# First group of a conditional attention kernel: other loads, weights transposed by output block, wv turned by VectorE and DMA

**Trace summary.** One profiled execution on the slowest core, in us unless ns is written; L12 is line 12 of the kernel. 1 busy time (PEld: TensorE's weight loads), 2 busy tenths in 40 slices (PEclk: granted clock), 3 DMA queues, 4 the chain that ended last, 5 costly groups with the idle time before them and its releaser, 6 DMA issues.

```text
span 463.9 us, 13610 instructions
## 1 busy us (share of the span) xinstructions
PE 443.4 (96%) x5860; PEld 350.5 (76%) x5860; DVE 281.2 (61%) x345; ACT 130.5 (28%) x209; POOL 128.8 (28%) x77
## 2 busy tenths in 40 slices
PE   6699988999999999999999999999999999999997
PEld 6377666878887788878787688887887788888875
DVE  2342878388744877288752876457762877457742
ACT  3412534132411541123411423124401423112400
POOL 3000453044400641034400543015600543015600
PEclk9899998999999999999999999999999999999999
DMA  7750035202442043502453034601444024300232
GB/s 187 251 132 0 16 80 140 55 4 68 116 143 54 13 112 110 142 7 47 111 150 70 3 83 124 162 12 31 108 142 97 4 65 131 81 4 1 69 116 90
DMA packets 39289, 38.63 MB, mean 83 GB/s; under 512 B 8962, under 2 KB 25410, under 8 KB 39234
## 3 DMA queue, kind: packets, MB, share of 16 engines
q1 hardware_dynamic: 36706, 36.16, 29.4%
q10 hardware_dynamic: 2400, 1.57, 1.4%
q0 software_dynamic: 128, 0.07, 0.1%
HBM read 13.66 MB, written 8.39 MB: 48 GB/s over the span
## 4 chain that ended last, share of the span: by engine, by line
PE 79%; SPq 7%; DVE 6%; DMA 3%; issue 3%; ACT 1%; DVEq 0%
PE work L685 49%; PE work L717 18%; PE score L742 5%; PE av L757 4%; PE score L665 3%; SPq L205 2%; SPq L187 1%; DMA w_sb<-in_L_cond_weights_dram 1%; DVE prob L485 1%; DMA probT<-probT 1%; SPq L195 1%; SPq L194 1%; DVE rowmax L492 1%; DVE QT L477 1%; DVE rowsum L496 1%
## 5 line engine op out<-in xcount | busy, mean ns | idle before, releaser
L288 POOL TENSOR_TENSOR prob<-prob,rowmax 128x1024 f32<-128x1024 f32 x32 | 61.6, 1926 | 267.4 <-DVE rowmax L492 267.4
L293 POOL TENSOR_TENSOR prob<-prob,rowinv 128x1024 f32<-128x1024 f32 x32 | 62.8, 1965 | 38.6 <-DVE rowinv L498 38.6
L317 ACT ACTIVATE KT<-work 128x512 f32<-128x512 f32 x32 | 19.1, 598 | 128.0 <-PE work L685 128.0
L685 PE MATMUL work<-x1T_h,wqT_l 128*128 128x512 f32 x128 | 52.7, 412 | 1.1 <-DVE QT L477 1.0
L685 PE MATMUL work<-wvT_h,x1T_l 128*128 128x512 f32 x128 | 51.0, 398 | 2.0 <-DVE woT_l L436 1.4
L685 PE MATMUL work<-x1T_h,wkT_l 128*128 128x512 f32 x128 | 51.7, 404 | 1.1 <-DVE QT L477 0.4
L485 DVE TENSOR_TENSOR prob<-score,mask 128x1024 f32<-128x1024 f32 x32 | 39.0, 1219 | 21.3 <-PE score L742 21.3
L685 PE MATMUL work<-x1T_l,wqT_h 128*128 128x512 f32 x128 | 50.7, 396 | 0.0
L685 PE MATMUL work<-x1T_h,wqT_h 128*128 128x512 f32 x128 | 50.3, 393 | 0.0
L685 PE MATMUL work<-x1T_h,wkT_h 128*128 128x512 f32 x128 | 50.0, 390 | 0.0
L685 PE MATMUL work<-x1T_l,wkT_h 128*128 128x512 f32 x128 | 49.9, 390 | 0.0
(11 more groups left out here) (69 smaller groups left out, 656.6 us busy)
## 6 DMA issues: line engine op xcount, KB each, us to landing
probT<-probT SPq DMA_DIRECT2D x64, 128.0 KB, 2.3
out_dram<-x SPq DMA_DIRECT2D x32, 256.0 KB, 2.0
x_sb<-in_x_dram SPq DMA_DIRECT2D x30, 256.0 KB, 4.3
x1T<-turned_x SPq DMA_DIRECT2D x112, 64.0 KB
prob<-in_L_cond_Wq_dram ACTq DMA_DIRECT2D x4, 256.0 KB, 4.7
prob<-in_L_cond_Wk_dram SPq DMA_DIRECT2D x1, 1024.0 KB, 5.3
x<-in_L_cond_Wv_dram SPq DMA_DIRECT2D x1, 1024.0 KB, 8.4
x<-in_L_cond_Wo_dram SPq DMA_DIRECT2D x1, 1024.0 KB, 11.5
```

What stands on the lines that cost most here:

```text
L288: nc.gpsimd.tensor_tensor(prob[:, c], prob[:, c], broadcast(rowmax, c), ALU.subtract).then_inc(shifted, 1)
L293: nc.gpsimd.tensor_tensor(prob[:, c], prob[:, c], broadcast(rowinv, c), ALU.mult).then_inc(normed, 1)
L317: return nc.scalar.activation(o, i, ACT.Copy)
L685: last = nc.tensor.matmul(bank, left[a](c), right[b](c), start=(n == 0), stop=(n == 3 * C - 1))
```

**Old kernel.**

| what | before |
|---|---|
| median time | 465.48 us |
| the profiled execution: time, span | 465.66 us, 463.9 us |
| TensorE busy | 443.4 us, 96% |
| TensorE busy in 0-12, 12-24, 24-36, 36-48, 48-60 us | 7.98, 8.09, 10.96, 11.02, 11.28 of 12 us |
| TensorE busy in 60-75 us, VectorE in the same | 11.28 and 11.10 of 15 us |
| TensorE busy in 75-129 us (group 1) | 53.95 of 54 us |
| TensorE waits late in the first group | 1.44 us for woT_l before v3, 2.03 us for probT before attend |
| first `attend` (line 757) starts | 74.79 us |
| granted clock in 12-24 us, in 24-75 us | 0.86, 1.00 |
| DMAs that move x1T of group 1 | 16, issued over 12.49 us from 55.16 us |

**Computes.**

```python
w = weights[conditions]                               # one 64x64 matrix for each sequence
x = x + einsum('bct,bcd->bdt', x, w)                  # mixes the tokens
q, k, v = x @ Wq.T, x @ Wk.T, x @ Wv.T                # 512x512 each, 16 heads of 32
q = q * min(cond, 4)
scores = where(causal, q @ k.T / sqrt(32), lowest)
x = x + (softmax(scores) @ v) @ Wo.T
```

**Modification.** In the prologue only block 0 of wq is loaded and transposed ahead of the first step. x, wq0 and the sequence matrices are spread over three issuing engines; the other blocks of wq are issued by ScalarE after the high part of block 0, and wv and wo after x of group 1. A fill of a weight is now one block of 128 outputs with all its inputs, and each projection of q and k follows directly behind the transposition of its own block. wv is turned by VectorE and moved by 16 DMAs through x1T. The first x1 is copied by ScalarE and VectorE in turn and transposed over the two `av` banks, and the first projection is made in two halves of 256 tokens. The first step of group 1 moves ahead of wk1. wk block 0 is no longer transposed before q0.

```diff
-    PROLOGUE = "wq0 wq1 wq2 wq3 t0 t1 t2 t3".split()
-    FIRST = ("wk0 q0 wk1 q1 wk2 q2 wk3 q3 wv0 k0 wv1 k1 wv2 k2 wv3 k3 wo0 v0 wo1 v1 wo2 v2 v3 wo3").split()
+    PROLOGUE = ["wq0"]
+    FIRST = "q0 wq1 q1 wq2 q2 wq3 q3 wk0 k0 wk1 k1 wk2 k2 wk3 k3 v0 wo0 v1 wo1 v2 wo2 v3 wo3".split()
...
             sp.dma_start(idx[:, :], idx_v).then_inc(idx_loaded, 16)
+            for h in range(2):
+                sp.dma_start(x_sb[h * HALF:(h + 1) * HALF, 0], x_v[0, h, :, 0]).then_inc(x0_loaded[0], 16)
             sp.wait_ge(idx_loaded, 16)
-            load_w(0, range(0, GB, 2), w0_loaded)
-            for h in range(2):
-                sp.dma_start(x_sb[h * HALF:(h + 1) * HALF, 1], x_v[0, h, :, 1]).then_inc(x0_loaded[1], 16)
-            sp.wait_ge(w0_loaded[GB - 1], 16)
+            load_w(0, W0_SP, w0_loaded)
+            sp.wait_ge(w0_loaded[W0_ACT[-1]], 16)
+            sp.wait_ge(w0_loaded[W0_POOL[-1]], 16)
...
+                if sec.first:
+                    sp.dma_start(raw["wv"], w_chunks["wv"]).then_inc(raw_loaded["wv"], 16)
+                    load_w(g + 1, W1_SP, [w_loaded] * GB)
+                    sp.dma_start(raw["wo"], w_chunks["wo"]).then_inc(raw_loaded["wo"], 16)
+                    move_wv()
+                    move_x1T(g + 1)
...
             def move_x1T(g):
+                if isinstance(g, int) and g == 1:
+                    sp.wait_ge(wv_low, C)
...
         @block.scalar
+            load_wq(0)
             for h in range(2):
-                act.dma_start(x_sb[h * HALF:(h + 1) * HALF, 0], x_v[0, h, :, 0]).then_inc(x0_loaded[0], 16)
+                act.dma_start(x_sb[h * HALF:(h + 1) * HALF, 1], x_v[0, h, :, 1]).then_inc(x0_loaded[1], 16)
+            act.wait_ge(idx_loaded, 16)
+            for b in W0_ACT:
+                load_one_w(act, 0, b, w0_loaded[b])
...
             def first_section(sec):
+                for j in range(1, C):
+                    weight_high(sec, "wq", j)
+                weight_high(sec, "wk", 0)
+                k_copy(sec, 0)
...
+                weight_high(sec, "wk", 2)
+                k_copy(sec, 2)
+                for c in range(C):
+                    wv_hi(c)
+                weight_high(sec, "wk", 3)
+                k_copy(sec, 3)
...
         @block.vector
             def first_section(sec):
+                q_scale(sec, 0)
+                weight_low(sec, "wq", 1)
+                q_scale(sec, 1)
+                weight_low(sec, "wq", 2)
+                q_scale(sec, 2)
+                turn_wv(0)
+                turn_wv(1)
+                weight_low(sec, "wq", 3)
+                turn_wv(2)
+                turn_wv(3)
+                q_scale(sec, 3)
+                add_eye(1)
+                weight_low(sec, "wk", 0)
+                turn_x1(1, 1, 0)
+                turn_x1(1, 1, 1)
+                weight_low(sec, "wk", 1)
+                turn_x1(1, 1, 2)
+                turn_x1(1, 1, 3)
+                weight_low(sec, "wk", 2)
                 for c in range(C):
-                    weight_low(sec, "wk", c)
-                    q_scale(sec, c)
...
+                    wv_lo(c)
+                weight_low(sec, "wk", 3)
                 mask_scores(0, 0)
...
         @block.tensor
-                    last = nc.tensor.transpose(bank[:, c * P:(c + 1) * P], raw[k][:, c, j * P:(j + 1) * P], ident[:, :])
+                    last = nc.tensor.transpose(bank[:, c * P:(c + 1) * P], raw[k][:, j, c * P:(c + 1) * P], ident[:, :])
...
+            def first_q(sec):
+
+                bank = start_fill(sec, "q0")
+                pe.wait_ge(emptied[prologue.bank("wq0")], prologue.filled("wq0"))
+                for half in range(2):
+                    pe.wait_ge(x1T_low, 2 * half + 2)
+                    t = slice(half * 256, (half + 1) * 256)
+                    for j in range(C):
+                        for w, xT in ((wT_l, x1T_h), (wT_h, x1T_l), (wT_h, x1T_h)):
+                            last = nc.tensor.matmul(bank[:, t], w["wq"][:, j, 0:P], xT[:, j, t],
+                                                    start=(j == 0 and w is wT_l),
+                                                    stop=(j == C - 1 and w is wT_h and xT is x1T_h))
+                last.then_inc(full[sec.bank("q0")], 1)
...
             def project_T(sec, kind, c):
                 k = "w" + kind
+                if sec.first:
+
+                    pe.wait_ge(emptied[sec.bank(f"{k}{c}")], sec.filled(f"{k}{c}"))
...
             def first_section(sec):
-                for c in range(C):
-                    transpose_weight(sec, "wk", c)
+                first_q(sec)
+                for c in range(1, C):
+                    transpose_weight(sec, "wq", c)
                     project_T(sec, "q", c)
-                transpose_weight(sec, "wv", 0)
-
-                pe.wait_ge(emptied[sec.bank("wk3")], sec.filled("wk3"))
+                transpose_weight(sec, "wk", 0)
                 project_T(sec, "k", 0)
-                transpose_weight(sec, "wv", 1)
+                first_layer(1)
+                transpose_weight(sec, "wk", 1)
                 project_T(sec, "k", 1)
-                transpose_weight(sec, "wv", 2)
+                transpose_weight(sec, "wk", 2)
+                project_T(sec, "k", 2)
                 scores(sec, 0)
-                project_T(sec, "k", 2)
-                transpose_weight(sec, "wv", 3)
-                first_layer(1)
+                transpose_weight(sec, "wk", 3)
                 project_T(sec, "k", 3)
-                transpose_weight(sec, "wo", 0)
-                pe.wait_ge(emptied[sec.bank("wv3")], sec.filled("wv3"))
+                pe.wait_ge(wv_low, C)
                 project_v(sec, 0)
                 scores(sec, 1)
+                transpose_weight(sec, "wo", 0)
+                project_v(sec, 1)
                 transpose_weight(sec, "wo", 1)
-                project_v(sec, 1)
+                project_v(sec, 2)
                 transpose_weight(sec, "wo", 2)
-                project_v(sec, 2)
                 project_v(sec, 3)
                 transpose_weight(sec, "wo", 3)
```

More of the change, by code:

```diff
@@ L33, in cond_attention_kernel @@
     assert S == HALF and TOK == 512 and D == 512 and G >= 3 and (G - 2) % GENS == 0
-    PROLOGUE = "wq0 wq1 wq2 wq3 t0 t1 t2 t3".split()
-    FIRST = ("wk0 q0 wk1 q1 wk2 q2 wk3 q3 wv0 k0 wv1 k1 wv2 k2 wv3 k3 wo0 v0 wo1 v1 wo2 v2 v3 wo3").split()
+    PROLOGUE = ["wq0"]
+    FIRST = "q0 wq1 q1 wq2 q2 wq3 q3 wk0 k0 wk1 k1 wk2 k2 wk3 k3 v0 wo0 v1 wo1 v2 wo2 v3 wo3".split()
     STEADY = "q0 k0 q1 k1 q2 k2 q3 k3 v0 v1 v2 v3 o0 o1 o2 o3".split()
     EPILOGUE = "o0 o1 o2 o3".split()
-    HIGHS = [f for f in PROLOGUE + FIRST if f[0] in "wt"]
+    HIGHS = [f for f in PROLOGUE + FIRST if f[0] == "w"]
+    W0_SP, W0_ACT, W0_POOL = (0, 1, 2), (3, 4, 5), (6, 7)
+    W1_SP, W1_POOL = (0, 1, 2, 3), (4, 5, 6, 7)
     class Section:
@@ L139, in cond_attention_kernel @@
         x0_loaded = [sem(f"x0_loaded{a}") for a in range(2)]
+        w1_loaded = {b: sem(f"w1_loaded{b}") for b in W1_POOL}
+        wv_turned = sem("wv_turned")
+        wv_moved = sem("wv_moved")
+        wv_high = sem("wv_high")
+        wv_low = sem("wv_low")
+        x1_0_copied = sem("x1_0_copied")
+        x1_0_full = sem("x1_0_full")
         x_loaded = sem("x_loaded")
@@ L178, in cond_attention_kernel, with load_one_w @@
         raw_loaded["wv"] = y_moved
+        def load_one_w(engine, g, b, loaded):
+            a, h, m = b // 4, b // 2 % 2, b % 2
+            s = engine.value_load(idx[0:1, bass.ds(g * GB + b, 1)], min_val=0, max_val=NCOND - 1)
+            engine.dma_start(w_sb[h * HALF:(h + 1) * HALF, a, m, :],
+                             cond_w[bass.ds(s, 1)].rearrange("o c d -> (o c) d")).then_inc(loaded, 16)
+        turned_wv = V[:].rearrange("q p d -> q (p d)").rearrange("q (j c b) -> q j c b", c=C, b=B32)
         block = ctx.enter_context(nc.Block())
@@ L192, in load_w, with move_turned @@
                 for b in batches:
[L193 to L202, removed]
+                    load_one_w(sp, g, b, loaded[b])
+            def move_turned(turned, moved):
                 for k in range(R):
@@ L205, in move_x1T, with move_wv @@
                         sp.dma_start(x1T[k * B32:(k + 1) * B32, :, i * P:(i + 1) * P],
-                                     turned_x1[i * B32:(i + 1) * B32, k:R * C:R, :, :].rearrange("q c p b -> q c (p b)")
-                                     ).then_inc(x1T_moved, 16)
+                                     turned[i * B32:(i + 1) * B32, k:R * C:R, :, :].rearrange("q c p b -> q c (p b)")
+                                     ).then_inc(moved, 16)
+            def move_x1T(g):
+                sp.wait_ge(x1_turned, g * PAIRS).then_inc(moving, 1)
+                if isinstance(g, int) and g == 1:
+                    sp.wait_ge(wv_low, C)
+                else:
+                    sp.wait_ge(x1T_low, g * C)
+                move_turned(turned_x1, x1T_moved)
+            def move_wv():
```

(137 more changed lines are left out.)

28 lines of the change are left out of this document (7 added, 21 removed).

**Outcome.** New time over old: 1.0182, so slower.

The changed kernel takes 471.97 us (median of 4 runs, 470.8 to 477.62) against 465.0 us (463.1 to 466.33) for the kernel before on the same chip: ratio 1.0182 with a 95% interval of 1.0113 to 1.025. It is slower by 1.8% by this ratio; the two medians lie 7.0 us, 1.5%, apart, well inside the interval. The span of the profiled execution went from 463.9 to 470.7 us.

What follows compares the result with a forecast made beforehand. TensorE, with no gap to give from about 79 us, was taken as the bound, so only the first group counts: -5 + 6 + 0.7 + 3 - 3.5, about +1 us, giving 466.5 us, range 460 to 472 us.

Steps and rivals of the forecast that it cites:

- q0 ends 5 us earlier: Start of the first group: earlier landing of the sequence matrices, halved first q and shared copies end q0 about 5 us earlier.
- a landing near 10 us: Loads at the start: with 0.75 MB of wq out of the way, the sequence matrices land near 10 us instead of 13.14.
- Each of six blocks waits 1.0 us more: q1 to k2: each product waits about 1.35 us for high and low parts instead of 0.35; 6 us in all.
- VectorE's turns of wv cost q3 0.7 us: Ahead of wq3's low part: two turns of wv on VectorE add 0.7 us.
- the split of wv costs k3 3 us: Before k3: VectorE first makes four low parts of wv, each like 0.81 us; some 3 us more.
- k3 starts 4 to 5 us later: Middle of the first group: gain at the start and added waits together start k3 4 to 5 us later than before.
- Some 3.5 us is given back at the end: End of first group: fewer or moved wv transpositions, waits of 1.44 and 2.03 us mostly absorbed by slack; some 3.5 us.
- The way to the other side: First group: loads land near 8 us, shorter VectorE chain to attend hides middle waits; 459 us; faster by over 1%: 0.22.

**Why the prediction was wrong: the waits were priced, the border to group 1 was not.**

The main cause of the measured time: in the changed kernel each weight block of q and k is transposed directly ahead of the product that uses it, and TensorE stands idle while ScalarE makes the high part (0.60 us) and VectorE the low part (0.69 us). The seven waits, from q1 (the product for the second block of q) to k3 (the last block of k), last 11.5 us together. With the transpositions put one fill ahead and the rest of the change kept, the ratio to the kernel before fell from 1.0182 to 1.0018; with nothing but seven such waits (10.1 us together) added to the kernel before, it rose to 1.0171. So such waits are enough for the loss, and without them nothing of it is left beyond 0.2%.

The forecast was 466.5 us, about no change, from a sum of -5 + 6 + 0.7 + 3 - 3.5 us. The measured time, 471.97 us, is 5.5 us above it. Point by point:

- *q0 ends 5 us earlier through the smaller loads, the shared copies and the halved q0.* In the two traces it ended 3.8 us earlier. The first step of group 0 began at 11.53 us instead of 13.84; a landing near 10 us was forecast, and the last sequence matrix landed at 10.78 us by the chain of waits. The direction was right, and the size is open by more than the 1.2 us that are missing: in this trace the first step ran at a granted clock of 0.50 and took 3.55 us, while in three further kernels with the same start (wv's splits moved; the parts of x1T moved forward; shorter row reductions) it ran at 1.00 and took 1.95 us, and q0 ended at 20.00, 19.42 and 19.59 us instead of 21.39.
- *Each of six blocks waits 1.0 us more, VectorE's turns of wv cost q3 0.7 us, the split of wv costs k3 3 us, and k3 starts 4 to 5 us later.* The rows show 1.41 to 1.46 us of waiting for five blocks, 2.13 us for q3 and 2.23 us for k3, and k3 started 5.55 us later, 57.95 us against 52.40. The stretch from q0 to k3 grew by 9.37 us where the terms made 9.7. The reading of the handover was right. The turns of wv were sized right, 0.72 us. The split of wv was not: with the splits of wv moved to where both engines sat idle, the wait of k3 fell from 2.23 to 1.41 us, so it was worth 0.82 us. k3's own handover of 1.41 us, which the sum did not list, made up for much of that.
- *Some 3.5 us is given back at the end, because the attention chain had slack.* This is the step that failed. Between k3 and attend (the product of the probabilities with v) the kernel did gain 2.34 us, nearly all from waits: the one of 1.44 us went, and the one of 2.03 us became 1.37 us, now for ScalarE's copy of v. But what was gained there was lost again behind it. After attend TensorE waited for the low parts of x1T, group 1's transposed input (0.29, 1.54 and 1.34 us), and then ran at half clock twice as long as before, so that the stretch from this attend to the second one was 4.64 us longer. The sum had no term for that. The balance is a loss of 2.3 us instead of a gain of 3.5 us: 5.8 us off, of which 4.6 us is the border that was left out and 1.2 us the gain that was put too high.

The waits meant, before:

```profile
69.30 0.50 PE L685 MATMUL work<-wvT_h,x1T_l 128*128 128x512 f32 x1 [1.44 <-DVE woT_l L436]
...
74.79 1.72 PE L757 MATMUL av<-probT,V 64*32 64x64 f32 x128 [2.03 <-DMA probT<-probT]
```

and the one left after:

```profile
78.00 1.55 PE L852 MATMUL av<-probT,V 64*32 64x64 f32 x128 [1.37 <-ACT V L352]
```

The two waits of the kernel before were taken for slack that would take up a late TensorE. They were not: VectorE's mask, maximum and sum begin only when TensorE's scores are there, so when TensorE comes late they come late too. With the splits' waits added to the kernel before, both of these waits stayed as long, 1.4 and 2.0 us. In the changed kernel VectorE began its last three low parts of x1T 5.27 us later than before, where k3 was 5.55 us late; first the row before, then the row after:

```profile
76.36 3.53 DVE L469 TENSOR_TENSOR x1T_l<-x1T,x1T_h 128x512 fp32r<-128x512 f32 x3
```

```profile
81.63 3.53 DVE L538 TENSOR_TENSOR x1T_l<-x1T,x1T_h 128x512 fp32r<-128x512 f32 x3
```

The way to the other side, that the waits of the middle hide in time TensorE loses anyway, with 459 us, did not happen for the same reason; it also put the landing of the loads near 8 us, which was 10.78 us.

The clock at the border to group 1, in the table by stage (stretch, length, TensorE's busy time, granted clock, DMA share, GB/s), first the kernel before:

```profile
75.00:76.00 1.00, 1.00 (x116) 0.82 0.80 260
76.00:79.00 3.00, 3.00 (x41) 0.50 0.94 248
79.00:80.00 1.00, 0.95 (x4) 0.97 0.29 59
```

and the changed kernel:

```profile
82.00:83.00 1.00, 0.69 (x3) 1.00 0.28 46
83.00:84.00 1.00, 0.27 (x2) 0.70 0.04 12
84.00:90.00 6.00, 5.39 (x13) 0.50 0.00 0
90.00:91.00 1.00, 1.00 (x6) 0.88 0.00 0
```

A granted clock of 0.50 is 1.2 GHz, 1.00 is 2.4 GHz. Before, TensorE had stood idle 2.03 us ahead of attend and then ran 3 us at 0.50; after, it had stood idle four times from 76.6 to 84.6 us (1.37, 0.29, 1.54 and 1.34 us) and ran at 0.50 until past 90 us, with products 0.43 us apart instead of 0.23. By the spacing of the products that cost some 1.6 us before and some 2.6 us after; the clock was already down during the last 1.2 us of idle time, where it cost nothing. The 3.2 us of waits for x1T_l and this 1.0 us more make 4.2 of the 4.64 us. The rest goes with the stops themselves: the products around a wait stand 0.33 to 0.39 us apart, beside the wait, instead of 0.23. The Trainium skill, "TensorE: Matmul & The Clock Gate", Part 1, says that the throttled clock is the default state and that activity releases it; the traces agree in that each fall to 0.50 at this border stands behind idle time of TensorE.

Why the change gains nothing even when its waits are mended: with the transpositions one fill ahead, attend starts at 68.80 us, 6.0 us earlier than in the kernel before, but the second attend only 1.7 us earlier (87.40 against 89.12), because TensorE waits 0.28, 1.53 and 0.84 us for x1T_l and runs 7 us at a clock of 0.53. With VectorE's row reductions there cut to 8 of 64 keys as well, which leaves out part of the softmax, the clock stays at 1.00, the second attend comes at 82.87 us and the time was 460.1 us, ratio 0.9932. So a good part of the early gain was taken by VectorE's backlog; a further 3.4 us went in group 4, as the last section tells. The Trainium skill, "Perfetto Trace Analysis", section "Optimization Strategies", advises to optimize the engines that block the critical path when the matmul engine waits; that cut agrees for the mended kernel (3.4 us faster by the medians, each against its own runs of the kernel before 4.2 us). The same cut in the changed kernel brought nothing that its four times can show (ratio 1.019, 1.0124 to 1.0257, against 1.0182), though in its one trace the stretch from q0's end to the second attend was 4.1 us shorter: with the waits for the splits left in, the kernel stays slower than the kernel before by over 1%.

**What to carry to other kernels.**

Count the engines a tile passes between TensorE writing it and TensorE reading it, and keep at least one independent product in between: here two handovers of 0.6 and 0.7 us were hidden behind a 3 us product (what was left, some 0.4 us, was the wait for a bank) and cost 1.4 us each time without one, though VectorE was busy for only 5 of 12 us. Before calling a later wait slack that will take up a delay, ask what starts the chain it waits for: if that chain starts from the engine you delay, there is no slack. Price the start of the next stage separately, waits and clock together, since a gain brought to it early can be lost there.

**What the runs showed that was not expected.**

In the changed kernel TensorE stands idle once in group 4, behind attend, for something that the profile does not show:

```profile
258.76 0.19 PEld L772 LDWEIGHTS work<-x1T_h,wqT_l 128*128 128x128 f32 x1 [1.91 <-issue]
...
258.76 0.50 PE L772 MATMUL work<-x1T_h,wqT_l 128*128 128x512 f32 x1 [1.77 <-issue]
```

All five kernels built on the changed one have the like near there (1.8 to 2.3 us); the kernel before and the one with waits added to it have 0.4 and 0.8 us. In the changed kernel the lag behind the kernel before grows over group 4 from 6.6 to 8.0 us. In the kernel with the transpositions one fill ahead the gap is 2.25 us and 3 to 4 us at a clock of 0.50 follow from about 251 us, and where its attend at 246.30 us was still 2.6 us ahead of the kernel before (248.88), the next one, at 290.17 us, is 0.8 us behind (289.4). That trace is of the slowest of its ten executions (465.57 us; the median is 463.46), so the part at half clock need not be in all of them. With the row reductions shortened too, the lead shrinks over group 4 from 6.1 to 3.2 us. Gaps of like length went with different clocks: behind 1.92 us (the kernel with wv's splits moved) and 2.25 us the clock fell to 0.50 for some 3.5 us, behind 1.77 us (the changed kernel) and 2.13 us (the same with shorter row reductions) it stayed at 1.00. The diff changes nothing in group 4 itself. No run here shows the cause; that the instruction stream reaches TensorE late there was not tried.

Halving q0's tokens did not cost speed in itself: the 256-wide products follow each other at 0.12 us, half of the 0.23 us of the 512-wide ones, but the 24 of them took 3.12 us against 2.98 us for the 12 before.
